# The mixer's layernorm folded around its rank-64 projection, in a three-stage macaron layer on eight cores

## What was changed

P3 is now filled with -mean in place of -mean/sigma. The projection reads the cast, not normalized x from LN; one more matmul adds the mean's part as the outer product of WBRB's column sums (WBRSR) and a bf16 row of -mean (NMRB); the copy of P6 to SPAD becomes a multiplication by the spread 1/sigma (SREP) and moves from ScalarE to VectorE. D*normalized x is made in FW by two VectorE operations for each tile, which stand in the program behind the write of SPAD. The 16 ScalarE operations that made it are gone. At the start WBRSR is filled by 16 small matmuls.

```diff
+        for c2 in range(NDT):
+            p.st("tensor",
+                 lambda e, c2=c2: e.matmul(
+                     P7[0:1, 0:64], BONE[:, :], WBRB[:, c2 * 64:(c2 + 1) * 64],
+                     start=(c2 == 0), stop=(c2 == NDT - 1)),
...
+        p.st("vector", lambda e: e.tensor_copy(WBRSR[0:1, :], P7[0:1, 0:64]),
+             waits=[ps_ready[7], tz_wbrsr], inc=(eV, 1))
...
         def emit_ln_mix(pre):
...
-            p.st("vector", lambda e: e.tensor_tensor(
-                ZT[0:1, 512:1024], STATA[0:1, 0:TC], ZT[0:1, 0:512], OP.mult),
+            p.st("scalar", lambda e: e.copy(NMRB[0:1, :], P0[0:1, :]),
+                 waits=[pre_ln["t_stats"], tz_nmrb], inc=(eS, 1))
+            t_nmrb = p.tok(eS)
+            p.st("vector", lambda e: e.tensor_copy(
+                ZT[0:1, 512:1024], STATA[0:1, 0:TC]),
                  waits=[t_rstd, t_rep_prev], inc=(eV, 1))
...
-            for dtile in range(NDT):
-                p.st("vector",
-                     lambda e, dtile=dtile: e.scalar_tensor_tensor(
-                         LN[:, dtile * TC:(dtile + 1) * TC], Xr[:, dtile, :],
-                         1.0, P2[:, :], OP.mult, OP.mult),
-                     waits=[t_rep_prev], inc=(eV, 1))
-                p.st("vector",
-                     lambda e, dtile=dtile: e.scalar_tensor_tensor(
-                         LN[:, dtile * TC:(dtile + 1) * TC], P3[:, :],
-                         1.0, LN[:, dtile * TC:(dtile + 1) * TC], OP.mult, OP.add),
-                     waits=[p.tok(eV)], inc=(eV, 1))
...
+            p.st("vector", lambda e: e.tensor_copy(SREP[:, :], P2[:, :]),
+                 waits=[t_rep_prev, t_srep_free], inc=(eV, 1))
...
         def emit_mixer(pre=False, fuse_next=False):
...
-            for c2 in range(NDT):
-                p.st("scalar",
-                     lambda e, c2=c2: e.activation(
-                         FW[:, c2 * TC:(c2 + 1) * TC], LN[:, c2 * TC:(c2 + 1) * TC],
-                         AF.Copy, scale=DCOL[:, c2:c2 + 1]),
...
             for c2 in range(NDT):
                 p.st("tensor",
                      lambda e, c2=c2: e.matmul(
                          P6[0:64, :], WBRB[:, c2 * 64:(c2 + 1) * 64],
                          LN[:, c2 * TC:(c2 + 1) * TC],
-                         start=(c2 == 0), stop=(c2 == NDT - 1)),
-                     waits=[tile_tok[c2]] + ([t_wbrb, ps_free[6]] if c2 == 0 else []),
-                     inc=(ePE, 1) if c2 == NDT - 1 else None)
+                         start=(c2 == 0), stop=False),
+                     waits=[sq_tok0[c2][1]] + ([t_wbrb, ps_free[6]] if c2 == 0 else []))
+            p.st("tensor", lambda e: e.matmul(
+                P6[0:64, :], WBRSR[:, :], NMRB[:, 0:TC], start=False, stop=True),
+                 waits=[t_nmrb, t_wbrs], inc=(ePE, 1))
             t_s0 = p.tok(ePE)
-            p.st("scalar", lambda e: e.copy(SPAD[0:64, :], P6[0:64, :]),
-                 waits=[t_s0, t_spad_free, tz_sp], inc=(eS, 1))
+            p.st("vector", lambda e: e.tensor_tensor(
+                SPAD[0:64, :], P6[0:64, :], SREP[0:64, :], OP.mult),
+                 waits=[t_s0, t_srep, t_spad_free, tz_sp], inc=(eV, 1))
...
+            for c2 in range(NDT):
+                p.st("vector",
+                     lambda e, c2=c2: e.tensor_tensor(
+                         FW[:, c2 * TC:(c2 + 1) * TC], LN[:, c2 * TC:(c2 + 1) * TC],
+                         P3[:, :], OP.add),
...
+                p.st("vector",
+                     lambda e, c2=c2: e.scalar_tensor_tensor(
+                         FW[:, c2 * TC:(c2 + 1) * TC], P2[:, :],
+                         DCOL[:, c2:c2 + 1], FW[:, c2 * TC:(c2 + 1) * TC],
+                         OP.mult, OP.mult),
+                     waits=[p.tok(eV)], inc=(eV, 1))
+            t_dln = p.tok(eV)
```

More of the change, by code:

```diff
@@ L136, in build_nc @@
         NONESB = SB("NONESB", [128, 1], BF16)
+        WBRSR = SB("WBRSR", [128, 64], BF16)
+        BONE = SB("BONE", [128, 1], BF16)
         PONES = SB("PONES", [128, 1], BF16)
@@ L331, in build_nc @@
         t_srows = p.tok(eV)
+        p.st("gpsimd", lambda e: e.memset(WBRSR[:, :], 0.0), inc=(eG, 1))
+        tz_wbrsr = p.tok(eG)
+        p.st("gpsimd", lambda e: e.memset(BONE[:, :], 1.0), inc=(eG, 1))
+        t_bone = p.tok(eG)
+        for c2 in range(NDT):
[3 more added lines that the diff above has]
+                     start=(c2 == 0), stop=(c2 == NDT - 1)),
+                 waits=[t_wbrb, t_bone, ps_free[7]] if c2 == 0 else [],
+                 inc=(ePE, 1) if c2 == NDT - 1 else None)
+        ps_ready[7] = p.tok(ePE)
+        p.st("vector", lambda e: e.tensor_copy(WBRSR[0:1, :], P7[0:1, 0:64]),
+             waits=[ps_ready[7], tz_wbrsr], inc=(eV, 1))
+        ps_free[7] = p.tok(eV)
+        t_wbrs = p.tok(eV)
         wupTr = wupT.rearrange("(c p) i -> p c i", p=128)
@@ L506, in emit_ln_ffn @@
                 P2[:, :], ONE1, RST, start=True, stop=True),
-                 waits=[t_rstd, t_p23_free, t_norm_prev, t_su, t_memset],
+                 waits=[t_rstd, t_p23_free, t_norm_prev, t_memset],
                  inc=(ePE, 1))
@@ L517, in emit_ln_mix @@
         def emit_ln_mix(pre):
-            nonlocal t_rep_prev, t_nmr_prev, t_p23_free, t_norm_prev
+            nonlocal t_rep_prev, t_nmr_prev, t_p23_free, t_norm_prev, t_srep_free
             if not pre:
@@ L534, in emit_ln_mix @@
                 P2[:, :], ONE1, RST, start=True, stop=True),
-                 waits=[t_nmr_prev, t_p23_free, t_norm_prev, t_su, t_memset])
+                 waits=[t_nmr_prev, t_p23_free, t_norm_prev, t_memset])
             p.st("tensor", lambda e: e.matmul(
@@ L538, in emit_ln_mix @@
             t_rep_prev = p.tok(ePE)
-            tile_tok = [None] * NDT
-            for dtile in range(NDT):
-                p.st("vector",
-                     lambda e, dtile=dtile: e.scalar_tensor_tensor(
-                         LN[:, dtile * TC:(dtile + 1) * TC], Xr[:, dtile, :],
-                         1.0, P2[:, :], OP.mult, OP.mult),
-                     waits=[t_rep_prev], inc=(eV, 1))
-                p.st("vector",
-                     lambda e, dtile=dtile: e.scalar_tensor_tensor(
-                         LN[:, dtile * TC:(dtile + 1) * TC], P3[:, :],
-                         1.0, LN[:, dtile * TC:(dtile + 1) * TC], OP.mult, OP.add),
-                     waits=[p.tok(eV)], inc=(eV, 1))
[L551 to L554, removed]
+            p.st("vector", lambda e: e.tensor_copy(SREP[:, :], P2[:, :]),
+                 waits=[t_rep_prev, t_srep_free], inc=(eV, 1))
+            t_srep = p.tok(eV)
+            t_p23_free = t_srep
+            t_norm_prev = t_srep
+            return sq_tok, t_nmrb, t_srep
         def emit_ffn(do_prep, pre=False, fuse_next=False):
@@ L750, in emit_mixer @@
         def emit_mixer(pre=False, fuse_next=False):
-            nonlocal t_FW_free, t_LN_free, t_x_ready, t_spad_free
-            tile_tok = emit_ln_mix(pre)
-            for c2 in range(NDT):
-                p.st("scalar",
-                     lambda e, c2=c2: e.activation(
-                         FW[:, c2 * TC:(c2 + 1) * TC], LN[:, c2 * TC:(c2 + 1) * TC],
-                         AF.Copy, scale=DCOL[:, c2:c2 + 1]),
[L758 to L761, removed]
+            nonlocal t_FW_free, t_LN_free, t_x_ready, t_spad_free, t_srep_free
+            sq_tok0, t_nmrb, t_srep = emit_ln_mix(pre)
             for c2 in range(NDT):
@@ L766, in emit_mixer @@
                          LN[:, c2 * TC:(c2 + 1) * TC],
-                         start=(c2 == 0), stop=(c2 == NDT - 1)),
-                     waits=[tile_tok[c2]] + ([t_wbrb, ps_free[6]] if c2 == 0 else []),
-                     inc=(ePE, 1) if c2 == NDT - 1 else None)
+                         start=(c2 == 0), stop=False),
[3 more added lines that the diff above has]
+                 waits=[t_nmrb, t_wbrs], inc=(ePE, 1))
             t_s0 = p.tok(ePE)
-            p.st("scalar", lambda e: e.copy(SPAD[0:64, :], P6[0:64, :]),
-                 waits=[t_s0, t_spad_free, tz_sp], inc=(eS, 1))
-            t_spad = p.tok(eS)
+            p.st("vector", lambda e: e.tensor_tensor(
+                SPAD[0:64, :], P6[0:64, :], SREP[0:64, :], OP.mult),
+                 waits=[t_s0, t_srep, t_spad_free, tz_sp], inc=(eV, 1))
+            t_spad = p.tok(eV)
             ps_free[6] = t_spad
+            for c2 in range(NDT):
[3 more added lines that the diff above has]
+                         P3[:, :], OP.add),
+                     waits=[t_rep_prev] + ([t_FW_free[0], t_FW_free[1], t_dcol]
+                                           if c2 == 0 else []),
+                     inc=(eV, 1))
+                p.st("vector",
[5 more added lines that the diff above has]
+            t_dln = p.tok(eV)
             t_y = t_s0
@@ L798, in emit_mixer @@
                 if fuse_next:
-                    sq_tok[dtile] = emit_sq(dtile, [p.tok(eV)],
-                                            [t_dln] if dtile == 0 else ())
```

(1 more changed line is left out.)

## The computation

```python
x = u                                            # 4 x 4096 tokens, 2048 wide, f32
x = x + 0.5 * ffn(layernorm(x))                  # inner width 8192
x = x + mixer(layernorm(x))
x = x + 0.5 * ffn(layernorm(x))

def mixer(u):
    state = u @ W_b_rank @ W_b_state             # 2048 -> 64 -> 256
    state = butterfly(state, A_factors)          # 8 linear levels
    y = state @ W_c_rank @ W_c_model             # 256 -> 64 -> 2048
    return y + D_vec * u

def ffn(x):
    x = fwht(x * SU_ug) / 64
    g = silu(x @ W_gate.T * sg) * (x @ W_up.T * su)
    return fwht(g * SU_dp) / 64 @ W_down.T * (Wscale_dp * 64)
```

## Baseline

| | |
|---|---|
| runs of the kernel before | 7550.93 and 8529.19 us (median 8040.06) |
| profiled execution, its own time | 7558.72 us |
| its span on the slowest core (core 3) | 7557.2 us |
| spans of the eight cores | 7443.5 to 7557.2 us |
| PE busy (matmul) | 5912.2 us, 78% |
| DVE busy | 1573.1 us, 21% |
| ACT busy | 705.2 us, 9% |
| chain that ended last, by engine | PE 67%, DMA 23%, DVE 6%, issue 2%, ACT 1% |

### Profiler output for the unedited kernel

How to read it: one execution, slowest core, us unless ns; L and a number is a source line. 1 busy time by engine, 2 the same in 40 slices (tenths; PEclk the granted TensorE clock), 3 DMA queues, 4 the chain that set the end, 5 groups by cost and what they waited for, 6 DMA issues and landing times.

```text
span 7557.2 us, 67735 instructions; the slowest of 8 cores (7443.5 to 7557.2 us)
## 1 busy us (share of the span) xinstructions
PE 5912.2 (78%) x25716; PEld 2554.8 (34%) x25716; DVE 1573.1 (21%) x3598; ACT 705.2 (9%) x1100; POOL 224.6 (3%) x159
## 2 busy tenths in 40 slices
PE   4434343333969996999699979997899889987999
PEld 1111111111424442444244434443344334433444
DVE  3332332333041102110411021103210021023100
ACT  0111011011011000100100000101000000011000
POOL 2101011100000000000000000000000000000000
PEclk8666666666979998999799989998999999998999
DMA  7989999987414443444134433442344434422444
GB/s 100 125 101 117 108 117 104 116 104 98 164 45 151 153 153 123 152 155 153 65 134 155 157 134 139 151 156 89 111 152 156 161 114 154 156 112 88 152 156 150
DMA packets 510511, 978.55 MB, mean 129 GB/s; under 512 B 409782, under 2 KB 409782, under 8 KB 426166
## 3 DMA queue, kind: packets, MB, share of 16 engines
q1 hardware_dynamic: 110168, 839.70, 31.2%
q0 software_dynamic: 397728, 100.97, 17.8%
q10 hardware_dynamic: 2304, 33.56, 1.9%
HBM read 1024.79 MB, written 117.44 MB: 151 GB/s over the span
## 4 chain that ended last, share of the span: by engine, by line
PE 67%; DMA 23%; DVE 6%; issue 2%; ACT 1%; POOL 0%; DVEq 0%; ACTq 0%; POOLq 0%; SPq 0%
PE P L722 24%; PE P L653 21%; PE P L661 20%; DMA scr_ug<-wupT 10%; DMA scr_ug<-wgaT 6%; DMA WD<-wdnT 4%; DVE WD L408 1%; DVE FW L600 1%; DVE LN L600 1%; DMA WUG<-scr_ug 1%; PE P L438 1%; PE P L443 1%; DMA X<-uT 1%; DVE LN L542 1%; DMA outT<-X 1%
## 5 line engine op out<-in xcount | busy, mean ns | idle before, releaser
L653 PE MATMUL P<-FW,WUG 128*128 128x512 bf16 x8192 | 1990.3, 399 | 696.7 <-DMA WUG<-scr_ug 219.5
L661 PE MATMUL P<-FW,WUG 128*128 128x512 bf16 x8192 | 1851.6, 379 | 0.0
L722 PE MATMUL P<-G,WD 128*128 128x512 bf16 x8192 | 1780.1, 381 | 64.4 <-DMA WD<-scr_dn 50.2
L653 PEld LDWEIGHTS P<-FW,WUG 128*128 128x128 bf16 x8192 | 829.5, 102 | 1784.8 <-issue 919.6
L722 PEld LDWEIGHTS P<-G,WD 128*128 128x128 bf16 x8192 | 803.6, 98 | 1040.9 <-issue 82.5
L661 PEld LDWEIGHTS P<-FW,WUG 128*128 128x128 bf16 x8192 | 801.6, 98 | 966.5
L678 DVE SCALAR_TENSOR_TENSOR G<-P,WSCU,SIL 128x512 bf16<-128x512 f32 x512 | 384.3, 751 | 3317.0 <-ACT SIL L671 3317.0
L671 ACT ACTIVATE SIL<-P,WSCG 128x512 bf16<-128x512 f32 x512 | 351.9, 687 | 3774.9 <-PE P L661 3212.2
L408 DVE TENSOR_TENSOR WD<-WD 128x128 bf16<-128x128 bf16 (+5 forms) x2016 | 556.6, 351 | 620.6 <-ACT WD L386 606.3
L378 PE MATMUL P<-WD,H128B 128*128 128x512 bf16 x256 | 135.8, 580 | 484.9 <-DMA WD<-wdnT 444.4
L731 DVE SCALAR_TENSOR_TENSOR X<-P,WSC,X 128x512 f32<-128x512 f32 x128 | 96.1, 751 | 1673.5 <-PE P L722 1673.5
(11 more groups left out here) (77 smaller groups left out, 841.7 us busy)
## 6 DMA issues: line engine op xcount, KB each, us to landing
WUG<-scr_ug SPq DMA_DIRECT2D x512, 1024.0 KB
WD<-scr_dn SPq DMA_DIRECT2D x128, 2048.0 KB
scr_ug<-wupT POOLq DMA_DIRECT2D x64, 512.0 KB, 21.8
scr_ug<-wgaT POOLq DMA_DIRECT2D x64, 512.0 KB, 19.5
WD<-wdnT POOLq DMA_DIRECT2D x16, 2048.0 KB, 42.2
scr_dn<-WD ACTq DMA_DIRECT2D x16, 2048.0 KB, 22.4
X<-uT SPq DMA_DIRECT2D x4, 4096.0 KB
outT<-X SPq DMA_DIRECT2D x4, 4096.0 KB
```

What stands on the lines that cost most here:

```text
L653: lambda e, bU=bU, slu=slu, c2=c2: e.matmul(PS[bU][:, :], slu[:, c2 * 128:(c2 + 1) * 128], FW[:, c2 * TC:(c2 + 1) * TC], start=(c2 == 0), ...
L661: lambda e, bG=bG, slg=slg, c2=c2: e.matmul(PS[bG][:, :], slg[:, c2 * 128:(c2 + 1) * 128], FW[:, c2 * TC:(c2 + 1) * TC], start=(c2 == 0), ...
L722: lambda e, b=b, sld=sld, c=c: e.matmul(PS[b][:, :], sld[:, c * 128:(c + 1) * 128], G[:, c * TC:(c + 1) * TC], start=(c == 0), stop=(c == ...
```

## Expected

VectorE was taken to bound the mixer: 6 + 0.7 + 23.4 = 30.1 us against 24.9, less 0.3, about 4.9 us a mixer, 20 over four. Beside 7551 us it expected 7571, range 7540 to 7615.

## On the chip

The kernel after took 7479.28 us in the median of 11 runs (7429.59 to 8543.89), the kernel before, run beside it, 8295.05 us in the median of 10 (7550.93 to 8529.19). The change made the kernel 1.4% faster; 1.4% of 7551 us is some 103 us. The two profiled executions, which the rows come from, are 80 us apart.

The account below looks back on a forecast made before the run.

Parts of the forecast that it names:

- within 2%: Whole kernel: the time after the change stays within 2% of before; chance 0.93.
- SPAD's multiplication: Mixer: first in VectorE's order, in series after the projection matmuls and before the pairs; 0.7 us.
- 4.9 us for each mixer: Mixer: longer stretch from spread statistics to residual pass, 30.1 us against 24.9, less 0.3.
- The pairs: Mixer, ahead of the residual pass: 16 pairs of VectorE operations, about 1.46 us each, 23.4 us against 22.3 before.
- The row of -mean: Mixer: copied and no longer multiplied (0.68 us before), giving back 0.3 us.
- the matmuls' lead: Mixer: 17 projection matmuls in series before SPAD's multiplication; 7.3 us slow, 3.7 fast, 6 taken.
- The fast way round: Mixer: pair's first operation at about 0.42 us, TensorE fast throughout; 1.7 us gained per mixer, near 7544; no separate chance.
- the setup's 2 us: Kernel start: the added matmuls take some 2 us, under the weight transfers.

## Afterwards

### Why the prediction was wrong

The prediction expected 7571 us beside the 7551 of before, with a range of 7540 to 7615, as all four mixers would become longer by 20 us together. The median measured is 7479.28 us, and by the ratio over undisturbed executions the kernel is 1.4% faster than before. That the change stayed within 2% came out as forecast, but by luck: the mixers did become longer, and a gain that the prediction didn't consider outweighed them.

**The mixer: right in kind.** The prediction said that VectorE bounds the mixer, that ScalarE's 16 operations for each mixer weren't on the path, and that the change puts the projection's matmuls and SPAD's multiplication in series with 16 pairs of VectorE operations. All of it is in the trace of after. With ScalarE's operations taken out of the kernel before (which leaves D times the normalized x out of the result), the mixer kept its 24.9 us to the first residual operation.

**Its size: 4.9 us for each mixer was predicted, 3.1 measured.** The pairs were priced at 23.4 us and took 23.16; SPAD's multiplication was priced at 0.7 and delayed the next operation by 0.61. The row of -mean was to give back 0.3 and gave 0.14 (4.94 us from it to the spread statistics before, 4.80 after). The copy of the spread 1/sigma to SREP, a new VectorE operation of 0.69 us that the sum leaves out, ran beside the matmuls. The term that was mis-sized is the matmuls' lead, priced at 6 us: SPAD's multiplication started 4.35 us after the statistics were in VectorE's hands. The 17 matmuls began 0.24 us ahead of VectorE's first operation, and the 16 of them with WBRB took 4.06 us in all, where 16 at the slow pace of 0.43 us would take 6.9 and 16 at the fast one of 0.216 would take 3.5: TensorE ran most of them at its higher level, 2.4 GHz. The windows of the f32 matmuls before them and of the later ones, core 3 of after (us, PE busy (instructions), granted clock, DMA share, GB/s):

```profile
6686.10:6689.80 3.70, 3.61 (x4) 0.50 0.00 0
6690.90:6694.10 3.20, 3.20 (x16) 1.00 0.00 0
```

The granted clock doubled from 0.50 to 1.00 after 3.7 us of f32 matmuls and about 1 us of bf16 ones, TensorE having been idle for 8.17 us before.

The Trainium skill, page "TensorE: Matmul & The Clock Gate", Part 1, describes an engine that begins at 1.2 GHz and changes to 2.4 GHz while matmuls go on. The trace agrees in these two windows, 0.50 and then 1.00.

**The fast way round didn't happen.** The rival was that the first operation of a pair would run at about 0.42 us for its bf16 source; it took 0.68, as in the old pair (0.69). Its other source is still a PSUM bank in f32. A sum of the same size with both sources in bf16 and outside PSUM does take 0.42 in this kernel (core 3 of before, mean ns of one behind the comma):

```profile
L600 DVE TENSOR_TENSOR FW<-LN 128x512 bf16<-128x512 bf16 x128 | 43.7, 417 | 0.8
L577 DVE TENSOR_TENSOR FW<-P,SREP 128x512 bf16<-128x512 f32 x128 | 78.8, 681 | 3.3 <-PE P L570 1.3 <-DVE SREP L510 1.1
```

Whether the PSUM bank or the f32 of the other source holds it back, no run separates.

**The step that failed: the first FFN was taken as fixed.** The prediction summed the mixers only, put the setup's 2 us "under the weight transfers" and left those transfers at their length. Measured, they are what changed. On the slowest core the first mixer's residual pass began at 2082.5 us and not at 2167.9, 85.4 us earlier, with the casts of the up and gate weights landing after 19.6 and 17.8 us in the median and not 21.8 and 19.5, and the last of them issued 98.5 us earlier; the rest of the kernel was 5.1 us longer. The difference of the two, 80.3 us, is the whole difference of the profiled spans (7557.2 and 7476.9 us). **The kernel is faster because the casting transfers that bound its first FFN landed sooner (119 GB/s against 112 there, at the same granted clock), not because of anything in the mixer's own time.**

**What brings this is shown only in part.** With the new mixer alone, its setup moved behind the first FFN so that all instructions up to the first mixer are those of before, the undisturbed dies (all four cores with a mean granted clock over 0.87) took 7436.2 us against 7510.7 for before; with the old mixer and only the change's setup at the start (two memsets, 16 matmuls, one copy) they took 7574.9 against 7568.8. So the new mixer's presence in the program is what counts, though it first runs after the stage that gets shorter. It can't act through the order of the work ahead of it, which is unchanged. The number of ScalarE's instructions isn't the reason: with 64 ScalarE instructions added at the end the kernel after kept the gain (7425.5 us against 7503.4), and before without its 64 showed none (7498.3). Nor is the place of the up and gate scratch: 1 MB further on it took 23 ± 10 us off before, and after with the same move still stood 71 us below that. One memset added behind all work of before didn't do it either (7601.8 ± 28.5 us against 7568.8 ± 14.5), nor do the tensors that the change adds, which the kernel with only the setup has as well. Nor did a packet of the casts become quicker: it took 53.8 ns of a DMA engine before and 53.9 after, and the engines worked on these packets for 79.5% of the stretch from 200 to 1600 us in place of 76.6%. Why the engines spent more of the time on them isn't shown. No run changed the place of the instructions in memory by itself, and the path stays open.

**What could have been seen beforehand.** In the profile of before, the three casting transfers made up 20% of the span on the chain that ended last (10, 6 and 4%, about 1500 us), and the first residual operation started at 2066.4 and 2072.0 us on the two cores of one pair, and at 2162.9 and 2167.9 on those of the next, in the same execution of the same instructions. A stage that differs by 96 us between pairs is no constant to lean a forecast of 20 us on, and the time is that of the slowest core. The range should have reached some 100 us further down. That the gain would come, and with this sign, couldn't be read there.

The Trainium skill says in "HBM Reference", Specifications (TRN2), that the two NeuronCores of a domain share its bandwidth. The trace agrees as far as it goes: the two cores of a pair began their residual pass within 10 us of each other in every pair of before, and the pairs up to 96 us apart. It isn't so in every trace: with 64 ScalarE instructions added to the kernel after, cores 2 and 3 began it 66 us apart. The Trainium skill's page "DMA: Bandwidth & Descriptors", Specifications, gives 512 B as the smallest transfer for full rate; 409782 of the 510511 packets here are smaller, and no run here changed their size.

### What to carry to other kernels

Price a change to a quiet stage by its own chain, which worked here within 2 us for each mixer, but read from all cores how much the stages bound by transfers scatter before calling the rest of the kernel constant. When a result is larger than the changed code can give, compare the start of one landmark operation in both traces on every core: it tells in two numbers which stage holds the difference. Credit such a gain to the change only with controls of both kinds: here one with the new mixer and an unchanged first FFN, which kept the gain, and several with the old mixer in another program, which didn't show it. And don't count on carrying it to another kernel while its path is unknown.

### What was not expected of the hardware

- A stage got shorter in every kernel that holds the new mixer, which runs only after it. On one chip the first residual pass starts at 2084 and 2141 us with the old mixer and at 2007, 2019 and 2033 with the new (mean of eight cores, one trace each); on another at 2193 and 2225 with the old and at 2110 and 2150 with the new. The second number of each pair, and the 2110, are of traces in which some cores had a granted clock of only 0.60 to 0.62 in the stage. From 200 to 1600 us the transfers moved 119 and 117 GB/s in the mean of the cores with the old mixer and 123 to 125 with the new on the first of these chips, 111 and 110 against 118 and 117 on the second, and 117 against 121 in the traces of before and after.
- Cores of one execution differ by as much. With the setup alone, cores 0 and 3 from 200 to 1600 us (the last three numbers: granted clock, DMA share, GB/s):

```profile
200.00:1600.00 1400.00, 521.62 (x1714) 188.58 (x1749) 456.54 (x1562) 141.24 (x248) 143.26 (x109) 0.66 0.98 108
200.00:1600.00 1400.00, 576.56 (x1912) 204.97 (x1910) 492.21 (x1692) 157.49 (x276) 155.10 (x118) 0.67 0.99 118
```

- One and the same kernel, before, took 7568.8 ± 14.5 us in its undisturbed dies on one chip and 7503.4 ± 6.8 on another, a difference as large as the effect studied. On the slower chip a packet of the cast queue took 54.5 and 55.6 ns in two traces, on the faster one 52.6 to 52.9 in four (means of the eight cores).
